# A graph network with routed experts on one core: expert assignment on TensorE, rows gathered from a table

**Profile.** The page is one execution under the profiler, slowest core; times in us unless marked ns, Lnnn a source line. Parts: engine busy times, 40 slices in busy tenths (PEclk is TensorE's granted clock), DMA queues, the critical chain, the costliest instruction groups (busy, mean ns, idle before and its releaser), DMA issues. The chain is left out here.

```text
span 2812.5 us, 59679 instructions
## 1 busy us (share of the span) xinstructions
PE 2399.4 (85%) x16218; PEld 1927.5 (69%) x16218; DVE 1882.8 (67%) x7037; ACT 1412.3 (50%) x4548; POOL 1267.2 (45%) x1290
## 2 busy tenths in 40 slices
PE   5895869998873699956999999999999999268994
PEld 3785537886641365634999999999999998146663
DVE  8585799999866343254667666666666666865545
ACT  1583004444421122234888888888888886611110
POOL 1245777777762873033544444444444441004441
PEclk9686589999996799988999999999999998568997
DMA  5503333444461454133322222222233243152124
GB/s 175 148 29 91 99 97 100 103 104 102 105 88 61 140 174 150 58 92 119 84 73 70 74 71 72 73 71 72 72 73 72 71 73 104 58 211 68 64 61 156
DMA packets 257279, 265.66 MB, mean 94 GB/s; under 512 B 143364, under 2 KB 207743, under 8 KB 256580
## 3 DMA queue, kind: packets, MB, share of 16 engines
q0 software_dynamic: 57008, 150.20, 20.0%
q1 hardware_dynamic: 196644, 108.40, 13.9%
q10 hardware_dynamic: 3312, 3.28, 0.3%
HBM read 198.47 MB, written 63.28 MB: 93 GB/s over the span
## 5 line engine op out<-in xcount | busy, mean ns | idle before, releaser
L2214 POOL DMA_INDIRECT l_rows<-xl_tab,l_ra x454 | 443.4, 977 | 570.8 <-DMA l_ra<-rec_a 479.5
L2355 DVE CUSTOM_DVE_ANT_0 l_junk<-l_ps_lb,l_pen 128x256 bf16<-128x256 f32 x908 | 331.3, 421 | 281.7 <-PE l_ps_lb L2317 281.5
L1017 POOL DMA_INDIRECT room_a<-h_tab,c_rec x432 | 440.4, 1019 | 137.0 <-issue 79.9
L1064 PE MATMUL c_ps<-room_a 128*128 128x256 f32 x864 | 310.6, 449 | 94.2 <-DVE room_a L1346 51.6
L1064 PEld LDWEIGHTS c_ps<-room_a 128*128 128x128 f32 x864 | 161.3, 211 | 193.7 <-DVE room_a L1346 126.2
L1034 ACT ACTIVATE s_cum<-iota_f,c_row_f 128x128 f32<-128x128 f32 x391 | 122.8, 389 | 313.5 <-PE c_ps_s L1102 208.0
L2287 PE MATMUL l_ps_ag<-l_val,l_hot 128*128 128x260 f32 x908 | 256.5, 405 | 0.5 <-issue 0.5
L2252 ACT ACTIVATE l_val<-l_rows,l_val 128x64 f32<-128x64 f32 x908 | 241.7, 337 | 7.4
L2242 ACT ACTIVATE room_a<-room_a,l_cexp x908 | 241.2, 345 | 0.9 <-issue 0.8
L2277 PE MATMUL l_bank_l<-g_att_d,l_rz 128*128 128x4 f32 x1816 | 240.4, 253 | 0.3 <-ACT l_rz L2264 0.3
L2317 PE MATMUL l_ps_lb<-ident,l_ls 128*128 128x128 f32 x1816 | 235.2, 273 | 0.0
(11 more groups left out here) (574 smaller groups left out, 5607.3 us busy)
## 6 DMA issues: line engine op xcount, KB each, us to landing
m_w<-in_L_ffn_w SPq DMA_DIRECT2D x16, 1024.0 KB, 7.3
rec_a<-room_a SPq DMA_DIRECT2D x114, 102.0 KB
l_ra<-rec_a SPq DMA_DIRECT2D x227, 51.0 KB, 2.1
e_w<-in_L_ffn_W SPq DMA_DIRECT2D x16, 512.0 KB, 11.9
l_rows<-xl_tab,l_ra POOLq DMA_INDIRECT x454
room_a<-h_tab,c_rec POOLq DMA_INDIRECT x432, 2.8
xrr_tab<-q_xrr SPq DMA_DIRECT2D x25, 256.0 KB, 2.0
f_xrr<-xrr_tab SPq DMA_DIRECT2D x5, 1280.0 KB, 13.2
```

Of the source, the lines that this page charges most:

```text
L1017: pool.indirect_dma_start(rows[:, u, :], None, K["h_tab"], bass.IndirectOffsetOnAxis(ap=rec[:, n % RSLOTS, k, 0:1].bitcast(I32), axis=0)). ...
L1064: pe.matmul(ps[s % NB][:, :], hot[:, u, :], rows[:, s % RU, :], start=True, stop=True).then_inc(s_agg, 1)
L2214: pool.indirect_dma_start(rows[:, u, j, :], None, K["xl_tab"], bass.IndirectOffsetOnAxis(ap=ra[:, u, j, A_SRC:A_SRC + 1].bitcast(I32), axi ...
L2355: dve.tensor_tensor_reduce(junk[:, h, :], ps_lb[:, h, :], pen[:, v3, :], 1.0, -3.0e38, ALU.add, ALU.max, tmax[:, v3, h:h + 1]).then_inc(S[ ...
```

**Old kernel.**

| | before |
|---|---|
| time, median of 3 runs | 3043.75 us |
| lowest and highest | 3033.27, 3071.56 us |
| span of the profiled execution, first to last instruction | 2812.5 us |
| PE busy | 2399.4 us, 85% of the span |
| DVE, ACT, POOL busy | 67%, 50%, 45% |
| first stage (`prepare`) | 0 to about 256 us |
| convolution | about 256 to 846 us |
| first expert stage | 846 to about 1197 us |

**Computes.**

```python
x = x + _L0_gnn_ref(_layernorm(x, axis=-1), src, dst, edge_weight, ...)
x = x + _L0_ffn_ref(_layernorm(x, axis=-1)[None], ...)[0]
...
def _L0_ffn_ref(h, gate_w, gate_b, w1, b1, w2, b2):
    logits = x @ gate_w + gate_b
    probs = jax.nn.softmax(logits, axis=-1)
    idx = jnp.argmax(probs, axis=-1)
    prb = jnp.take_along_axis(probs, idx[:, None], axis=1)[:, 0]
    one_hot = jax.nn.one_hot(idx, E, dtype=jnp.float32)
    pos = (jnp.cumsum(one_hot, axis=0) * one_hot).sum(-1).astype(jnp.int32) - 1
    kept = pos < C
    buf = jnp.zeros((E, C, D)).at[idx, pos_safe].set(x, mode='drop')
    hmid = jax.nn.relu(jnp.einsum('ecd,edf->ecf', buf, w1) + b1[:, None, :])
    ybuf = jnp.einsum('ecf,efd->ecd', hmid, w2) + b2[:, None, :]
    y_tok = ybuf[idx, pos_g] * (prb * kept)[:, None]
    ...
```

**Change tried.** Instead of rows that are sent to their slots, each slot gets the number of its node, and the rows are fetched. The normalized tiles of the gate's pass are kept: SP stores each quad to a table `xn_tab` in node order. From `slot`, DVE takes the number of the partition (the low 7 bits) and of the column (one of COLS1 = 32), makes a one-hot of each, and PE multiplies the two with the node's number in between (25 matmuls, summed in PSUM): the result is the node of each slot, `of_slot`, with a row of the padding where the slot is empty. Three more columns, the weight split into three bf16 shares, give each slot's weight in the same way (25 matmuls). POOL then gathers the rows of each expert from `xn_tab`, 4 indirect DMAs of 128 rows: the first two experts at once, the others one behind each part of the record scatters. `xd_buf` and its fills with zeros are gone. ACT's scale comes from the tile `weight`. DVE waits for the first expert's gathers ahead of `staged` 0. The one-hots lie in the room of `hid`. The core of the diff, without the declarations:

```diff
@@ -462,16 +460,13 @@
             for k, name in enumerate(("L0_gnn_bias_l", "L0_gnn_bias_r")):
                 sp.dma_start(bias[:, k, :], a[name].partition_broadcast(P)).then_inc(s_w, 16)
-            sp.wait_ge(s_blank, 6)
+            sp.wait_ge(s_blank, 5)
             own = K["rec_c"][0:BLOCKS * P, :].rearrange("(p k) c -> p k c", p=P)
             for k in range(0, BLOCKS, FILL):
                 sp.dma_start(own[:, k:k + FILL, :], blank_c[:, :, :]).then_inc(s_filled, 16)
             rec_v = K["rec_a"][0:SUPER_ROWS, :].rearrange("(g p k) c -> g p k c", p=P, k=4)
             with sp.Fori(0, SUPER_ROWS // (4 * P)) as g:
                 sp.dma_start(rec_v[bass.ds(g, 1)].rearrange("o p k c -> p (o k) c"), blank[:, :, :]).then_inc(s_end, 16)
-            xd_v = K["xd_buf"][0:EXP0 * CAPR, :].rearrange("(g p k) d -> g p k d", p=P, k=8)
-            for g in range(EXP0 * CAPR // (8 * P)):
-                sp.dma_start(xd_v[g], zeros[:, :].rearrange("p (k d) -> p k d", k=1).to_broadcast([P, 8, D + 1])).then_inc(s_end, 16)
             sp.wait_ge(s_word, 1)
...
@@ -1462,11 +1472,12 @@
                 sp.dma_start(w1[:, u, :, :], a["L0_ffn_w1"][s].rearrange("(k p) f -> p k f", p=P)).then_inc(s_w[u], 16)
                 sp.dma_start(w2[:, u, :, :], a["L0_ffn_w2"][s].rearrange("(k p) f -> p k f", p=P)).then_inc(s_w[u], 16)
                 if s == 0:
-                    for k in range(U):
-                        sp.wait_ge(s_sent[k], 16 * len(range(k, NT, U)))
-                sp.dma_start(xin[:, u, :, :], K["xd_buf"][s * CAPR:(s + 1) * CAPR, :].rearrange("(q p) d -> p q d", p=P)
-                             ).then_inc(s_xin[u], 16)
-                if s == 0:
+                    for g, quad in enumerate(QUADS):
+                        sp.wait_ge(s_xn, quad[-1] + 1)
+                        first = quad[0] % U
+                        sp.dma_start(K["xn_tab"][quad[0] * P:(quad[-1] + 1) * P, :].rearrange("(t p) d -> p t d", p=P),
+                                     xn[:, first:first + len(quad), :]).then_inc(s_xnst[g % 2], 16)
+                if s == 1:
                     sp.wait_ge(s_b2, 1)
                     for k in range(3):
...
@@ -1509,12 +1520,24 @@
             pool.iota(pid[:, :], pattern=[[0, 1]], base=0, channel_multiplier=1,
                       allow_small_or_imprecise_dtypes=True).then_inc(s_pid, 1)
             pool.memset(A["att_d"][:, :, :], 0.0).then_inc(s_zero, 1)
-
-            for s in range(NT):
-                pool.wait_ge(s_to, 3 * s + 3)
-                pool.nop(nofuse=True)
-                pool.indirect_dma_start(K["xd_buf"], bass.IndirectOffsetOnAxis(ap=to_i[:, s % U:s % U + 1], axis=0),
-                                        xn[:, s % U, :], None).then_inc(s_sent[s % U], 16)
+            pool.iota(high, pattern=[[P, NT]], base=0, channel_multiplier=0,
+                      allow_small_or_imprecise_dtypes=True).then_inc(s_const, 1)
+            pool.iota(low[:, :], pattern=[[0, 1]], base=1, channel_multiplier=1,
+                      allow_small_or_imprecise_dtypes=True).then_inc(s_const, 1)
+            pool.iota(elsewhere, pattern=[[1, COLS1]], base=1, channel_multiplier=NPAD // P - 1,
+                      allow_small_or_imprecise_dtypes=True).then_inc(s_const, 1)
+
+            def gather(s):
+                wait(pool, s_xp, 2 * (s - 1))
+                for q in range(NQ):
+                    pool.indirect_dma_start(xin[:, s % 2, q, :], None, K["xn_tab"],
+                                            bass.IndirectOffsetOnAxis(ap=of_slot[:, s * NQ + q:s * NQ + q + 1], axis=0)
+                                            ).then_inc(s_xin[s % 2], 16)
+            for k in range(2):
+                pool.wait_ge(s_xnst[k], 16 * len(QUADS[k::2]))
+            pool.wait_ge(s_idx, 1)
+            gather(0)
+            gather(1)
             runs_of = K["rec_a"].rearrange("(n r) c -> n (r c)", r=RUN_A)
             for n in range(PARTS_A):
...
@@ -1525,6 +1548,7 @@
                         pool.indirect_dma_start(runs_of, bass.IndirectOffsetOnAxis(ap=K["to_a"][:, g, j:j + 1], axis=0),
                                                 stage[:, n % 2, q:q + RUN_A, :].rearrange("p r c -> p (r c)"), None
                                                 ).then_inc(s_scat[n % 2], 16)
+                gather(n + 2)
             for n in (PARTS_A - 2, PARTS_A - 1):
                 pool.wait_ge(s_scat[n % 2], part_sent(n))
...
@@ -1545,6 +1569,9 @@
             act.wait_ge(s_b1, 1)
             act.activation(b1t[:, :], ps_y[0][:, 0:EXP0 * NF], ACT.Copy).then_inc(s_b1t, 1)
             act.wait_ge(s_b1t, 1)
+            act.wait_ge(s_const, 5)
+            act.wait_ge(s_col, 1)
+            act.activation(coded[:, :, 1, :], hot_q[:, :, :], ACT.Copy, scale=low[:, :]).then_inc(s_low, 1)
             def inputs(s):
...
@@ -1607,9 +1636,19 @@
                       ).then_inc(s_rank, 1)
             pe.wait_ge(s_b1t, 1)
             pe.wait_ge(s_lg, 2)
+            pe.wait_ge(s_col, 2)
+            pe.wait_ge(s_low, 1)
+            for tile in range(NT):
+                pe.wait_ge(s_hr, tile // FIVE + 1)
+                mm = pe.matmul(ps_code, hot_r[:, tile, :], coded[:, tile, 0:2, :], start=(tile == 0), stop=(tile == NT - 1))
+            mm.then_inc(s_code, 1)
+            pe.wait_ge(s_share, 3)
+            for tile in range(NT):
+                mm = pe.matmul(ps_share, hot_r[:, tile, :], coded[:, tile, 2:5, :], start=(tile == 0), stop=(tile == NT - 1))
+            mm.then_inc(s_wt, 1)
             def inputs(s):
-                pe.wait_ge(s_xin[s % 2], 16 * (s // 2) + 16)
+                pe.wait_ge(s_xin[s % 2], 16 * NQ * (s // 2 + 1))
                 for k in range(2):
                     wait(pe, s_xc, 2 * s - 1 + k)
...
+                return dve.tensor_scalar(xn[:, s % U, :], x[:, s, :], mean[:, s:s + 1], rstd[:, s:s + 1],
                                          ALU.subtract, ALU.mult)
             for g in range(len(QUADS) + 2):
                 if g < len(QUADS):
                     wait(dve, s_xt, g - 1)
+                    wait(dve, s_xnst[g % 2], 16 * (g // 2))
                     for tile in QUADS[g]:
                         normal(tile).then_inc(s_xn, 1)
                 if g >= 2:
@@ -1683,7 +1723,7 @@
             o.then()
             dve.tensor_tensor(lg[:, :, :], lg[:, :, :], per_token(tmp[:, :]), ALU.subtract).then_inc(s_shift, 1)
             dve.wait_ge(s_exp, 1)
-            dve.wait_ge(s_const, 2)
+            dve.wait_ge(s_const, 5)
             o.did(dve.tensor_reduce(den[:, :], ex[:, :, :], AX.X, ALU.add))
             o.did(dve.tensor_scalar(lg[:, :, :], lg[:, :, :], 0.0, None, ALU.is_ge))
...
@@ -1737,16 +1777,51 @@
             o.did(dve.tensor_tensor(slot[:, :], slot[:, :], kept[:, :], ALU.mult))
             o.did(dve.tensor_tensor(from_i[:, :], absent[:, :], base[:, :], ALU.add))
             o.then()
-            o.did(dve.tensor_tensor(slot[:, :], slot[:, :], tok[:, :], ALU.add))
-            o.then()
-
-            for s in range(NT):
-                wait(dve, s_sent[s % U], 16 * (s // U))
-                if s < U:
-                    dve.wait_ge(s_xt, len(QUADS))
-                normal(s).then_inc(s_to, 1)
-                dve.tensor_copy(xn[:, s % U, D:D + 1], den[:, s:s + 1]).then_inc(s_to, 1)
-                dve.tensor_scalar(to_i[:, s % U:s % U + 1], slot[:, s:s + 1], 1.0, None, ALU.mult).then_inc(s_to, 1)
+            o.did(dve.tensor_tensor(slot_i, slot[:, :], tok[:, :], ALU.add))
+            o.then()
+            o.did(dve.tensor_scalar(part_i, slot_i, P - 1, None, ALU.bitwise_and))
+            o.did(dve.tensor_scalar(slot_i, slot_i, 7, None, ALU.logical_shift_right))
+            o.then()
+            o.did(dve.tensor_copy(part_f, part_i))
+            o.did(dve.tensor_copy(col_f, slot_i))
+            o.then()
+
+            def per_tile(v, n):
+                return v.rearrange("p (t o) -> p t o", o=1).to_broadcast([P, v.shape[1], n])
+
+            def numbers(n, tiles):
+                return K["iota_f"][:, 0:n].rearrange("p (o n) -> p o n", o=1).to_broadcast([P, tiles, n])
+            dve.tensor_tensor(hot_q[:, :, :], numbers(COLS1, NT), per_tile(col_f, COLS1), ALU.is_equal
+                              ).then_inc(s_col, 1)
+            for k in range(5):
+                some = slice(k * FIVE, (k + 1) * FIVE)
+                dve.tensor_tensor(hot_r[:, some, :], numbers(P, FIVE), per_tile(part_f[:, some], P), ALU.is_equal
+                                  ).then_inc(s_hr, 1)
+                if k == 0:
+                    dve.wait_ge(s_col, 1)
+                    dve.tensor_tensor(coded[:, :, 0, :], hot_q[:, :, :], per_tile(high, COLS1), ALU.mult
+                                      ).then_inc(s_col, 1)
+
+
+            for k in range(3):
+                o.did(dve.tensor_copy(share[:, k, :], den[:, :]))
+                o.then()
+                if k < 2:
```

(16 more changed lines are left out.)

44 lines of the change are left out of this document (29 added, 15 removed).

**Predicted.** The prediction took SP's `xd_buf` fills in the first stage, and PE's late start plus POOL's chain in the first expert stage, as bounds. 16.5 + 17.0 = 33.5 us off 3043.75 gives 3010 us; range for 8 in 10: 2995 to 3034.

**Effect.** Run time went down by 1.5%.

The changed kernel takes 3004.04 us (median of 4 runs, 2986.04 to 3006.19), before 3043.56 (median of 4): 39.5 us less. The ratio, estimated over all these runs and not from the two medians (0.9870), is 0.9851 (95% interval 0.9815 to 0.9888): clear of no change, and under 2%.

A forecast was written before the change was run, and what follows sets the result against it.

The forecast's parts named there:

- narrow range: Whole kernel: 3000 to 3021 us, from the fills' two bounds and some 8 us on POOL's chain either way.
- The time outside the span: Whole kernel: the median stands 231.25 us above the first profile's span of 2812.5, and that stays as it is.
- The fills: First stage: without the `xd_buf` fills SP stores `h_tab` sooner and ACT's 17.09 us wait goes; 16.5 us gained.
- The earlier start: First expert stage: indices at about 899.5, PE starts at 907.5 in place of 939.60, 32.1 us earlier.
- 2.3 us that the products of `coded`: First expert stage: DVE multiplying two tiles might hinder POOL's first gather group, making it 2.3 us later.
- POOL's price: First expert stage: a gather costs POOL as much as a scatter, 1.27 us, so 5.1 us for a group of four.
- rival of starving gathers: First expert stage: gathers hindered in POOL's queue eat the gain; at 4.5 us each, 65 us added, 3080; chance 0.04.
- Part 3, output 2, the sixth weights: First expert stage: part 3 ends 1.7 us later, delaying sixth weights; sixth expert 19.9 us earlier, stage end 17.0 us earlier.
- The sign that I had named: First expert stage: if the forecast is right, PE idles before the sixth expert until `w1`/`w2` land.
- The stores of `xn_tab`: Before the experts: SP's seven stores, up to 512 KB, are covered by other work and cost nothing; at worst 30 us.
- PE sets the pace: First expert stage: POOL's chain does not bind, so the stage gains 40.4 us; 2987 us in all; chance 0.08.

The follow-up runs named there:

- before_again: The kernel before, unchanged, profiled once more on the same chip as the unchanged changed kernel; span 3032.4 us, execution 3034.1 us.
- after_again: The changed kernel, unchanged, profiled once more on the same chip as before_again; 328.7 us from first expert to the stage's end.
- after_weights_behind: The changed kernel with SP's loads of the attention's weights moved from behind the third output's store to behind the fourth's; 2990.22 us, 0.9886 of before.

**Why the prediction was right, and where not.**

The forecast was 3010 us, 33.5 less; 39.5 were measured, inside the narrow range. The fills and the earlier start were right in their mechanism; that the part given back has the forecast size is luck. By its steps:

*The time outside the span.* I left 231 us between span and median as they were. That was wrong: 1.9 us lie outside. The rest is time in three stages that the first profile does not have, mostly standstills, 48 us of it in the stage that the change rebuilds. A difference of 8% between a span and a median should have been a question and not a constant.

*The fills, 16.5 us (15.3 to 18.2).* Right, in mechanism and size: 16 to 18 us by times, 16.9 between before_again and after_again, 19.0 between the first two profiles (21.7 with the fills put back).

*The earlier start, 32.1 us.* Right: 33.0. Indices 8.2 us after the slots (8.4 forecast), PE's products hidden, the first group of gathers as priced (5.33 us from 984.35 to 989.68). The 2.3 us that the products of `coded` might have cost this group came to 0.3 (1.26 us in place of 0.96). Here the Trainium skill (SBUF — State Buffer, Who interferes with whom), by which `tensor_tensor` does not hold up descriptor writing, is near the trace; but the last operation of `staged`, a `tensor_tensor` too, does hold up a gather (1.49 us from 1036.65, beside a gather of 2.09 us at 1036.87), as in the earlier trace rows. For that operation the measurement decides, and the page's inference does not hold for a gather. The same section has a `tensor_tensor` with both inputs in SBUF contend with GpSimd's reads; whether reading the indices is what waits here, no run shows.

*POOL's price.* 5.1 us for a group is right where DVE is idle, but a group behind a part meets the next `staged` and takes 9.6 us (1029.66 to 1039.27), and the second group, beside `staged` 0, takes 11.3 (989.68 to 1001.01). In place of the records the gathers are hindered now; the sum over both is as forecast: the last scatter of part 3 starts 158.6 us after the slots (1134.02), 159.1 forecast. In the rival of starving gathers 65 us more make 3075 us and not 3080.

*Part 3, output 2, the sixth weights: 15 of the 32 us given back.* The size was right (the stage gains 14.3 to 17.4 us, 17.0 forecast), and this step failed: the agreement is luck. In the later profiles nobody waits for these weights: moving what delays them gave nothing, and they are issued when the ring is free. The sign that I had named, PE idle before the sixth expert for `w1` or `w2`, did not come; that expert begins 244.9 us after the slots (1220.32) and not 193.8. It is POOL that takes the gain, but through how long it issues without a break beside a working PE, not through the order of queues.

This is the step that I built on the first profile, where the standstills are absent, and there too I had left out a row. What stopped PE ahead of the sixth expert was not a weight but that expert's rows:

```profile
1072.49 4.04 SPq L1467 DMA_DIRECT2D m_xin<-xd_buf  x1
...
1085.94 1.97 PE L1616 MATMUL m_ps_x<-ident,m_xin 128*128 128x128 f32 x8 [5.54 <-DMA m_xin<-xd_buf]
```

SP issued their load behind the weights. PE stood 5.54 us for them, and the rest of the 8.3 us went into slower matmuls behind the stop. The change itself takes this load off SP's list, so what stopped PE there could not stop it again; that the weights alone would was worked out, and in none of the profiles does a wait of PE end with their landing.

*The stores of `xn_tab`, nothing.* Right: 44 to 45 us from the stage's first load to the slots, as before, although DVE once waits 3.50 us for a store.

*The rival "PE sets the pace"* had the right bound with the wrong key: 250.5 us from the first expert is what PE needs without the records, and pacing POOL brings it to 273.6 with them.

Left open: why the first execution had no standstills at the same pace of POOL, by what path POOL's DMAs hold up signals between other engines, whether the recording of events takes part in it, and why the attention's gathers take 1085 to 1088 us after and 1074 in before_again, where nothing was changed (in the other kernels that read real records they lie between 1069 and 1085).

**What to carry to other kernels.**

Compare the span of a profile with the times before reading a row from it; where they differ by more than the microseconds outside (1.9 here), the profile lacks something that the timed runs have. An engine that issues gathers or scatters one behind the other can cost its neighbours more than its own queue shows: try short breaks in it before reordering anything, and count what they add to that engine, for where it is the bound they only cost (135 us in the convolution). And a gain at a stage's start counts only if what runs beside it is not stretched by the earlier start.

**What the hardware showed that was not expected.**

With POOL issuing an indirect DMA each 1.27 us, ACT stood still for up to 38.7 us at a time, and PE behind it for up to 34.3 (both in after_weights_behind), some 0.4 us lost for each us of POOL's stream in both kernels; at one each 1.61 us no wait without a sender is left on the expert lines, and with a pause behind every fifth one, of 5.3 us. In the changed kernel ACT took up a product 15.5 us after PE had ended it (1071.17 less 1055.67), with no sender of the signal in the profile. And the same kernel, with the same instructions, spanned 2812.5 us in one execution, with POOL issuing as fast, and 3032.4 in another.
